# Graph attention and a routed mixture of experts: single-batch routing, quads from step twelve, later phases, y rows ahead of rows

**Trace summary.** How to read it: one execution, slowest core, us unless ns; L and a number is a source line. 1 busy time by engine, 2 the same in 40 slices (tenths; PEclk the granted TensorE clock), 3 DMA queues, 4 the chain that set the end, 5 groups by cost and what they waited for, 6 DMA issues and landing times.

```text
span 474.5 us, 9780 instructions
## 1 busy us (share of the span) xinstructions
PE 367.4 (77%) x2489; PEld 320.6 (68%) x2489; DVE 264.9 (56%) x1283; ACT 284.0 (60%) x665; POOL 293.2 (62%) x317
## 2 busy tenths in 40 slices
PE   4757677688669999999999999889999999950000
PEld 3535555476459898898898899789999988850000
DVE  2687888888865669567477556312111112127691
ACT  2568576656676768768667445424555666655560
POOL 6122567777075237777777777777777777544561
PEclk9898799979888999999999999979999999995555
DMA  5876833333593434654485367299977799908992
GB/s 160 271 242 227 276 106 116 111 95 97 148 309 107 135 113 143 206 165 142 126 251 152 112 212 251 58 331 303 286 207 209 213 303 277 309 28 284 362 358 58
DMA packets 84646, 93.21 MB, mean 196 GB/s; under 512 B 8800, under 2 KB 64256, under 8 KB 84592
## 3 DMA queue, kind: packets, MB, share of 16 engines
q1 hardware_dynamic: 76176, 75.21, 51.6%
q0 software_dynamic: 8416, 17.38, 10.7%
HBM read 62.82 MB, written 29.75 MB: 195 GB/s over the span
## 4 chain that ended last, share of the span: by engine, by line
PE 47%; DVE 20%; DMA 10%; POOL 8%; issue 7%; ACT 3%; SPq 2%; ACTq 0%; POOLq 0%; DVEq 0%
PE bank L1176 19%; PE bank L1154 8%; DMA y_buf<-y_dram 4%; POOL rows_dram L468 4%; PE bank L1158 4%; PE bank L1160 3%; PE bank L1161 3%; DMA x_all<-in_x_dram 3%; POOL y_dram L437 3%; PE bank L1139 2%; DVE x_all L1007 2%; DVE upto L684 1%; DVE stats L739 1%; PE bank L1081 1%; DVE x_all L840 1%
## 5 line engine op out<-in xcount | busy, mean ns | idle before, releaser
L468 POOL DMA_INDIRECT rows_dram<-pay,row_i x128 | 124.6, 973 | 67.8 <-issue 36.6
L437 POOL DMA_INDIRECT y_dram<-y_sb,dest x135 | 129.4, 959 | 51.0 <-issue 36.0
L592 ACT ACTIVATE act_h<-bank,b_cols 128x512 f32<-128x512 f32 (+2 forms) x212 | 111.1, 532 | 69.4 <-PE bank L1161 41.6
L1176 PE MATMUL bank<-w_now,act_h 128*128 128x128 f32 x1080 | 149.6, 278 | 0.0
L1176 PEld LDWEIGHTS bank<-w_now,act_h 128*128 128x128 f32 x1080 | 142.2, 194 | 7.2
L962 DVE TENSOR_TENSOR y_sb<-bank,b_all 128x512 f32<-128x512 f32 (+2 forms) x53 | 26.4, 497 | 96.6 <-PE bank L1176 83.2
L1158 PE MATMUL bank<-xT_hi,w_now 128*128 128x512 f32 x100 | 47.4, 474 | 11.1 <-issue 10.2
L1154 PE MATMUL bank<-xT,w_small 128*128 128x128 f32 (+1 forms) x224 | 50.0, 320 | 1.9 <-ACT act_h L592 1.8
L1160 PE MATMUL bank<-xT_lo,w_now 128*128 128x512 f32 x100 | 40.6, 406 | 0.4 <-DVE xT_lo L942 0.4
L1161 PE MATMUL bank<-xT_hi,w_now 128*128 128x512 f32 x100 | 40.4, 404 | 0.0
L1154 PEld LDWEIGHTS bank<-xT,w_small 128*128 128x128 f32 x224 | 34.1, 190 | 6.4 <-ACT act_h L592 3.1
(11 more groups left out here) (151 smaller groups left out, 636.8 us busy)
## 6 DMA issues: line engine op xcount, KB each, us to landing
w_now<-in_L_ffn_W_dram SPq DMA_DIRECT2D x53, 256.0 KB, 4.7
w_now<-w_dram SPq DMA_DIRECT2D x25, 512.0 KB, 4.6
y_buf<-y_dram SPq DMA_DIRECT2D x16, 512.0 KB, 5.3
w_small<-in_L_ffn_W_dram SPq DMA_DIRECT2D x28, 256.0 KB, 3.9
xg<-rows_dram SPq DMA_DIRECT2D x25, 260.0 KB
x_all<-in_x_dram SPq DMA_DIRECT2D x16, 256.0 KB, 4.5
adj_ring<-in_adj_dram SPq DMA_DIRECT2D x16, 256.0 KB, 4.0
w_dram<-y_sb SPq DMA_DIRECT2D x8, 512.0 KB, 4.2
```

Of the source, the lines that this page charges most:

```text
L437: pool.indirect_dma_start(y_dram, bass.IndirectOffsetOnAxis(ap=dest[:, q % DESTS, t:t + 1], axis=0), y_sb[:, q % YS, t, :], None).then_inc ...
L468: pool.indirect_dma_start(rows_dram, bass.IndirectOffsetOnAxis(ap=row_i[:, k, j * G + g:j * G + g + 1], axis=0), pay[:, j % SLOTS, g, :], ...
L592: act.activation(act_h[:, i % 2, c, 0:rows_of(i)], bank[5 + c % 2][:, 0:rows_of(i)], ACT.Gelu, bias=column(b1_cols, which_expert, c)).then ...
L1176: last = pe.matmul(bank[out_bank(q)][:, t * D:(t + 1) * D], act_h[:, q % 2, c, t * P:(t + 1) * P], w2_now[:, q % W2S, c * P:(c + 1) * P], ...
```

**Starting point.**

| | before |
|---|---|
| median of 3 runs | 477.04 us (476.29 to 479.60) |
| profiled execution, own time | 476.51 us |
| its span | 474.5 us |
| PE, PEld busy | 367.4 us (77%), 320.6 us (68%) |
| DVE, ACT, POOL busy | 264.9, 284.0, 293.2 us |
| chain that ended last | PE 47%, DVE 20%, DMA 10%, POOL 8%, issue 7%, ACT 3% |

**Reference program.**

```python
# x: (64, 128, 128), adj: (64, 128, 128) of 0 and 1
h = layernorm(x) @ W                                  # graph attention, per graph
e = leaky_relu(h @ (a1 + a2), 0.2)
att = softmax(where(adj > 0, e, -9e15), axis=2)
x = x + elu(att @ h)
xf = layernorm(x)                                     # 8192 tokens of 128
top_w, top_i = top_k(xf @ Wg + bg, 2)                 # 2 of 8 experts
gate = softmax(top_w)
out = sum over the token's two experts e of gate[e] * (gelu(xf @ W1[e] + b1[e]) @ W2[e] + b2[e])
return x + out                                        # hidden width 512, all float32
```

**Patch.** Every batch is routed as a group of its own (before, batches 6 to 13 went in pairs), so one scan over the four graphs and eight experts takes the place of eight short ones. Quads begin at step 12 instead of 13, and 18 instead of 16 lie beside the attention. There are twelve phases of mostly two quads instead of eight; most wait for one batch more than their quads strictly need. The y stores of all quads up to 2(t - 12) go ahead of the row stores of step t. The planning on VectorE is interleaved with the choice of experts, register loads follow the phases, the last adjacency load moves between the quads' loads, and the ends of the regions get a semaphore of their own.

```diff
-    EARLY = [6, 8, 10, 12, 14, NB]
+    EARLY = [(5, sure(5))] + [(b, sure(b - 1)) for b in range(7, NB - 1)] + [(NB - 1, sure(NB - 1)), (NB, sure(NB))]
...
-    PHASES = [(b, 0 if k == 0 else sure(EARLY[k - 1]), sure(b)) for k, b in enumerate(EARLY)] + [(NB, FULL, HALVES), (NB, HALVES, NQ)]
+    PHASES = [(b, 0 if k == 0 else EARLY[k - 1][1], end) for k, (b, end) in enumerate(EARLY)] + [(NB, FULL, HALVES), (NB, HALVES, NQ)]
...
-    ZONE = 13
+    ZONE = 12
     STEPS = NB + 5
-    LOADED = [(0, 1)] + [(q, min(q + 4, NQ)) for q in range(1, NQ, 4)]
+    LOADED = [(start, end) for _, start, end in PHASES[:-2]] + [(q, min(q + 4, NQ)) for q in range(FULL, NQ, 4)]
...
-        MOST = 2 * G
+        MOST = G
...
-        ALONE = 6
-        GROUPS = [(j, j + 1) for j in range(ALONE)] + [(j, j + 2) for j in range(ALONE, NB - 2, 2)] + [(NB - 2, NB - 1), (NB - 1, NB)]
+        GROUPS = [(j, j + 1) for j in range(NB)]
...
-                wait(sp, mask_made, t - RING + 1)
-                sp.dma_start(adj_ring[:, t % RING], adj_dram[t]).then_inc(adj_in[t % RING], 16)
+                if t < ZONE + RING:
+                    load_adjacency(t)
...
+                late = ZONE + RING + (i - 2 * LOADS + 1) // 2
+                if i >= 2 * LOADS - 1 and i % 2 == 1 and late < NB:
+                    load_adjacency(late)
-                if i == FULL - 1:
+                if i == FULL - 2:
 
                     sp.wait_ge(pad_made, 1)
-                    sp.wait_ge(experts_known, len(PHASES))
+                    sp.wait_ge(pads_known, 1)
...
             def rows_before(t):
 
-                if t < ZONE or t == STEPS - 2:
-                    return 0
-                return iterations(t)[0] - 1 if t < STEPS - 2 else iterations(t)[0] - 3
+                return max(2 * (t - ZONE), 0)
...
-                w = MOST + 1
-                for e in range(E if m < MOST else 1):
-                    v = [t[:, e, 0:m + 1] if m < MOST else t[:].rearrange("p e b -> p (e b)") for t in (upto, reset, member)]
-                    last = dve.tensor_tensor_scan(v[0], v[1], v[2], 0.0, ALU.mult, ALU.add)
-                last.then_inc(scanned, 1)
+                v = [t[:].rearrange("p e b -> p (e b)") for t in (upto, reset, member)]
+                dve.tensor_tensor_scan(v[0], v[1], v[2], 0.0, ALU.mult, ALU.add).then_inc(scanned, 1)
...
-                link(dve.tensor_tensor(ends[:], total[:], base[:, 0:E], ALU.add))
+                yield from linked(dve.tensor_tensor(ends[:], total[:], base[:, 0:E], ALU.add))
...
-                for _ in choice(n):
-                    pass
-                plan_after(group_ending(t - 6))
+                run(choice(n), plan_after(group_ending(t - 6)))
```

More of the change, by code:

```diff
@@ L1 @@
+import itertools
 from contextlib import ExitStack
@@ L228, in gat_moe @@
         sent = [sem(f"sent{i}") for i in range(SLOTS)]
-        experts_known = sem("experts_known")
+        experts_known, pads_known = sem("experts_known"), sem("pads_known")
         gap_exp, gates_made = sem("gap_exp"), sem("gates_made")
@@ L300, in register_of @@
         def register_of(quad):
-            return 0 if quad == 0 else 1 + (quad - 1) // 4 % 2 * 4 + (quad - 1) % 4
+            k, start = next((k, start) for k, (start, end) in enumerate(LOADED) if quad < end)
+            return k % 2 * 4 + quad - start
         def column(t, reg, c):
@@ L314, in _, with load_adjacency @@
             sp.dma_start(b_gate[:], bg.partition_broadcast(P)).then_inc(const_in, 16)
+            def load_adjacency(t):
+                wait(sp, mask_made, t - RING + 1)
+                sp.dma_start(adj_ring[:, t % RING], adj_dram[t]).then_inc(adj_in[t % RING], 16)
             for t in range(NB):
@@ L334, in _ @@
                                  pad[:, 0:SPARE].rearrange("p e t c -> p e (t c)")).then_inc(spare_out, 16)
-            start_at = [sp.alloc_register(f"row_at{i}") for i in range(9)]
-            of_expert = [sp.alloc_register(f"weights_of{i}") for i in range(9)]
+            start_at = [sp.alloc_register(f"row_at{i}") for i in range(8)]
+            of_expert = [sp.alloc_register(f"weights_of{i}") for i in range(8)]
             for r in range(WR):
@@ L361, in _ @@
                     start, end = LOADED[load_of(i)]
+                    sp.wait_ge(experts_known, phase_of(end - 1) + 1)
                     sp.load(start_at[register_of(start):register_of(end - 1) + 1], start_i[0:1, start:end])
@@ L573, in _ @@
                 copy_x2T(t - 4)
-            regs = [act.alloc_register(f"bias_of{i}") for i in range(9)]
+            regs = [act.alloc_register(f"bias_of{i}") for i in range(8)]
             def turned_high(q):
@@ L893, in plan @@
-                link(dve.tensor_tensor(step, at[:, 1:E + 1], at[:, 0:E], ALU.subtract))
-                link(dve.scalar_tensor_tensor(step, left, -float(unit), step, ALU.mult, ALU.add))
-                link(dve.tensor_tensor(beyond, quad[:, 0:number].unsqueeze(1).to_broadcast(shape),
-                                       upto_left.unsqueeze(2).to_broadcast(shape), ALU.is_ge))
-                link(dve.tensor_tensor(rows_beyond, beyond, step.unsqueeze(2).to_broadcast(shape), ALU.mult))
-                link(dve.tensor_reduce(expert[:, start:end], past[:, 0, 0:E - 1, 0:number].rearrange("p e s -> p s e"), AX.X, ALU.add))
@@ new lines, in plan @@
+                yield from linked(dve.scalar_tensor_tensor(quads_i[:, 0, :], ends[:], float(0 if full else unit - 1), at[:, 0:E], ALU.add, ALU.subtract))
+                yield from linked(dve.tensor_scalar(quads_i[:, 1, :], quads_i[:, 0, :], unit.bit_length() - 1, None, ALU.logical_shift_right))
+                yield from linked(dve.tensor_copy(left, quads_i[:, 1, :]))
+                yield from linked(dve.tensor_tensor_scan(upto_left, ones[:, 0:E], left, 0.0, ALU.mult, ALU.add))
+                yield from linked(dve.tensor_tensor(step, at[:, 1:E + 1], at[:, 0:E], ALU.subtract))
@@ new lines, in plan @@
+                yield from linked(dve.scalar_tensor_tensor(step, left, -float(unit), step, ALU.mult, ALU.add))
+                yield from linked(dve.tensor_tensor(beyond, quad[:, 0:number].unsqueeze(1).to_broadcast(shape),
+                                       upto_left.unsqueeze(2).to_broadcast(shape), ALU.is_ge))
+                yield from linked(dve.tensor_tensor(rows_beyond, beyond, step.unsqueeze(2).to_broadcast(shape), ALU.mult))
+                yield from linked(dve.tensor_reduce(expert[:, start:end], past[:, 0, 0:E - 1, 0:number].rearrange("p e s -> p s e"), AX.X, ALU.add))
@@ L904, in plan @@
+                yield from linked(dve.tensor_reduce(start_f[:, 0:number], rows_beyond.rearrange("p e s -> p s e"), AX.X, ALU.add))
+                yield from linked(dve.tensor_copy(expert_i[:, start:end], expert[:, start:end]))
+                yield from linked(dve.tensor_tensor(start_f[:, 0:number], start_f[:, 0:number], at[:, 0:1].to_broadcast([P, number]), ALU.add))
                 dve.scalar_tensor_tensor(start_i[:, start:end], quad[:, 0:number], float(unit), start_f[:, 0:number], ALU.mult, ALU.add
@@ L907, in plan, with run @@
                 if full:
[L909 to L912, removed]
+                    yield from linked(dve.tensor_tensor(before, left, upto_left, ALU.subtract))
+                    yield from linked(dve.tensor_scalar(before, before, float(number), 0.0, ALU.add, ALU.max))
+                    yield from linked(dve.tensor_tensor(before, before, left, ALU.min))
+                    yield from linked(dve.scalar_tensor_tensor(at[:, 0:E], before, float(unit), at[:, 0:E], ALU.mult, ALU.add))
             def plan_after(n):
                 if n is not None and phase_after(n) is not None:
-                    plan(phase_after(n))
+                    yield from plan(phase_after(n))
+            def run(*chains):
+                for _ in itertools.zip_longest(*chains):
+                    pass
             for t in range(ZONE):
@@ L933, in _ @@
                     place(n)
-                plan_after(group_ending(t - 6))
-            regs = [dve.alloc_register(f"bias2_of{i}") for i in range(9)]
+                run(plan_after(group_ending(t - 6)))
+            regs = [dve.alloc_register(f"bias2_of{i}") for i in range(8)]
             def turned_low(q):
@@ L989, in _ @@
                     place(n)
+            link(dve.tensor_tensor(ends[:], total[:], base[:, 0:E], ALU.add))
+            dve.tensor_copy(pad_row[:], ends[:]).then_inc(pads_known, 1)
+            dve.wait_ge(pads_known, 1)
             for i in range(AFTER, NQ + 2):
@@ L997, in _ @@
                 if i - AFTER < 3:
-                    plan(len(PHASES) - 3 + i - AFTER)
+                    run(plan(len(PHASES) - 3 + i - AFTER))
             dve.wait_ge(gap_exp, 1)
```

**Forecast.** TensorE was the bound before, GpSimd's stores close behind; TensorE's gain of 3 to 5 us would be taken back by GpSimd, full quads ending at 338 to 344 us against 341 us, hence 477 us, range 469 to 485 us.

**Effect.** New time over old: 1.0067, so slower.

The changed kernel takes 480.46 us (median of 20 runs, 476.91 to 484.18) against 476.80 us before, measured again beside it (20 runs). The ratio is 1.0067, 95% interval 1.0048 to 1.0086: slower by 0.7%, where no change was forecast. The profiled execution after has a span of 476.7 us (before 474.5). (The change makes thirteen phases, eleven of them of full quads; "twelve" above is a miscount. "Batch fifteen" means the fifteenth of the sixteen.)

What follows compares the result with a forecast made beforehand.

Steps and rivals of the forecast that it cites:

- TensorE alone would gain from the earlier quads: In the rearranged stretch, one attention step without quads goes and its quads join another step: TensorE by itself gains 3 to 5 us.
- The way from batch eight's first row store to the gathered quad 19: On GpSimd, 64 row and 56 y stores at 1.26 us, 151 us, then 7.6 us: quad nineteen starts near 297.5 us.
- the 7.6 us: Time from the last row store to the gathered quad, read as 302.2 to 309.8 us in the kernel before.
- Step twelve then ends near 119.4 - 2.5 + 21.4 = 138.3 us: End of the first step with quads, when batch eight can be stored and GpSimd's long run of stores begins.
- less the longer planning put into step ten I take 2.5 us for that: Early steps: eight scans, 0.72 us in each step, merged into one save 2.5 us net of longer planning.
- a step of about 21.4 us: Attention step that receives the removed step's quads, taken as 21.4 us long in the sum for step twelve's end.
- The place that stood at 341 us before: End of the last six full quads, 6.8 to 7.8 us each: forecast between 338 and 344 us.
- The strongest way to slower: Rows late already for quads fifteen and seventeen, TensorE's clock falling at each gap: 484 us; slower by over 1%, chance 0.27.

**Why the prediction missed: late rows were foreseen, their start too early by 4 us.**

The prediction said 477 us and no change. Measured were 480.46 us against 476.80 us (1.0067 times, 1.0048 to 1.0086), slower beyond what the measurement leaves open, if by less than 1%.

**The main cause.** The order of the stores in GpSimd's queue makes the gathered rows late, and TensorE waits for them. GpSimd stores a batch's token rows (a batch is four graphs) and the y rows of each finished quad (512 sorted rows), one indirect store every 1.26 us. Once two quads run beside the attention, it has eight stores of rows and eight of y in each step of 20 us. The change starts the quads one step earlier, which brings TensorE to its last quads earlier, and puts the y stores ahead of each batch's rows: 56 of them lie ahead of the rows of batch fifteen, where the kernel before had 36. So the last row store of that batch ended at 294.6 us, and TensorE waited 8.8 us for the rows of quads 15, 17 and 19. With only eight of these y stores moved behind the rows of batch fifteen, and no other edit, the kernel took 468.14 us, 0.9817 times the time before, and all waits for gathered rows fell from 9.6 to 1.0 us. With quads from step thirteen again (and the first planning interleaved) it took 471.60 us; with phases that wait only for the batches that they need, 472.54 us, with 4.4 us of waits left. Each of the three takes away the lateness by another way, in whole or in part, and each turns the loss into a gain.

**What the prediction had right.**
- TensorE alone would gain from the earlier quads, 3 to 5 us by its sum, and GpSimd would take it back. Two variants in which next to no rows are late, with quads from step twelve (468.14 us) and from step thirteen (471.60 us, also with the planning interleaved), lie 3.5 us apart. Without the late rows the changed kernel is 8.7 us faster than before (476.80 less 468.14), more than the sum had: the kernel before had a wait of its own of 3.0 us near 309.8 us, with the lower clock behind it, and this fell away too. That these make up the rest of the 8.7 us is argued, not shown.
- The way from batch eight's first row store to the gathered quad 19: 120 stores at 1.26 us and 7.6 us, 158.8 us in all; 159.1 us measured (142.15 to 301.20). This came out by luck, as two errors cancel. The stores took 152.5 us (142.15 to 294.61), as single ones lasted up to 1.5 us instead of 0.96. And the 7.6 us had been read from the end of the last row store but one, 302.16 us in the trace before; the last ended at 303.42 us, 6.4 us ahead of the quad, and after the change it was 6.6 us (294.61 to 301.20). Of this, 1.4 us is the landing of the stored rows after the store's own record has ended. The Trainium skill (Perfetto Trace Analysis, Summary: the profiler window per engine type) says that the record of a DMA issued by GpSimd ends with its last descriptor and leaves the data's movement out; the trace agrees, with a DMA of 2.37 us listed from the start of a store whose record is 0.95 us.

**The step that failed** is the beginning of that run of stores. The prediction let it begin when batch eight is placed, at the end of step twelve, the first step with quads. "Step twelve then ends near 119.4 - 2.5 + 21.4 = 138.3 us" was 142.15 us, 3.9 us late; the later steps pass it on, so quad 19 started at 301.20 us and not at 297.5 us. Two terms of the sum were wrongly sized:
- "less the longer planning put into step ten I take 2.5 us for that", the saving by the merged scans: nothing of it was left. The early steps did become shorter: batch one's first store came at 52.83 us instead of 54.60 us, batch six's at 105.17 us instead of 108.76 us. But step eleven, the next, took 14.0 us from store to store, against 10.3 to 10.4 us of the three ahead of it. The first phase is now planned in a step that also places a batch, and VectorE works on that plan alone, from the end of the placing to the next step's statistics, as its timeline in the changed kernel shows (the plan's first operation, its last, and the next step's first):

```profile
104.61 0.23 DVE L894 TENSOR_TENSOR ends<-total,base 128x8 f32<-128x8 f32 x1
...
108.39 0.17 DVE L917 SCALAR_TENSOR_TENSOR at<-quads,at 128x8 f32<-128x8 f32 x1
108.59 0.29 DVE L746 BATCH_NORM_STATS2 stats<-x_all 128x6 f32<-128x128 f32 x1
```

  That is 4.0 us. Step twelve's first quad, which needs this plan and the step after it, began at 119.3 us instead of the assumed 116.9 us.
- Step twelve taken as "a step of about 21.4 us": that was the length of TensorE's first step with quads in the kernel before. What counts is the time until the batch is placed, 22.98 us from batch seven's first store to batch eight's.

Interleaving that planning with the choice of experts brought batch seven's rows 1.7 us and batch eight's 0.5 us forward, and 478.38 us (1.0035, 1.0001 to 1.0069): too little to be told from the changed kernel. So the size of the failed terms is read from the trace, and that they alone make up the 0.7% is argued, not shown. In the profiled executions the first half (256 rows) is 2.2 us later than before. The place that stood at 341 us before, by which the prediction judged the end of the full quads, came at 343.2 us, inside its 338 to 344 us: part of the late start was made up, as the six quads took 42.0 us, near the short end of the foreseen 6.8 to 7.8 us each. The medians differ by 3.7 us, and no trace shows the remaining 1.5 us or so.

**The strongest way to slower** in the prediction had the rows late already for quads 15 and 17, and the clock falling at each gap. Both came: waits of 0.8 and 5.1 us, and a granted clock of 0.94 and 0.89 in the stretches with the waits. But the end was set by quad 19's rows, and in the profiled execution the six quads behind ran at 1.00 (42.0 us), where the kernel before had run behind its gap at 0.90. Whether the other runs were as lucky no trace shows; the 8 of the 20 with a granted clock of 0.918 or more over the whole kernel have a median of 478.85 us, the 12 below it 480.98 us. So the lower clock may be the part of the 3.7 us that the profiled execution lacks.

**What to carry to other kernels.**

Where one in-order engine feeds two consumers, lay out its queue by what is waited for next, and count its work per step before making the other engine faster: here eight stores in the wrong place cost 10 us, more than the 3.5 us of the earlier start. Look also at what the old order already did: the kernel before held its last y stores back, and the change gave that up. Holding stores back must not leave that engine idle earlier on: with 16 y stores held back from the first step on, GpSimd stood idle for 19.8 us and the kernel took 481.71 us; with eight held back only in the last three steps it took 468.14 us. And a term saved by shortening a step needs a look at what the change puts into the same step: 4.0 us of planning ate all that the shorter steps had saved.

**What was not expected of the hardware.**

GpSimd's pitch of 1.26 us per indirect store held in every profiled run, beside DMA shares from 0.4 to 0.96; with the few longer ones the mean was 1.27 us (151.5 us from the first start to the last of 120 stores). In the first step with quads TensorE stands for 4.0 us (125.9 to 129.9 us after; 135.1 to 139.1 us before) while ScalarE loads two function tables of 1.28 us each around its exponentials; the change moved this hole and didn't alter it.
